# Measurement product with the superposition as stationary operand, and amplitudes turned by TensorE before the output layer

## The edit

In `meas` the operands are swapped: a 128x128 chunk of the superposition is stationary and all 512 columns of the weights move past it, so that one product takes 4 matmuls of 512 columns instead of 16 of 128. The result has the batch on the partitions. For `post`, which needs it the other way round, a new step `ampT` turns the amplitudes by four TensorE transposes to a bank, and ScalarE copies them to SBUF. The steps `ampT` of tiles 0 to 2 stand after `square` of the last tile and ahead of `post` of tile 0, the one of tile 3 after `out` of tile 1. `post` waits for the copy and reads it.

```diff
+    steps += [("ampT", bt) for bt in range(last)]
     steps += [("post", 0), ("pos", 0), ("amp", last), ("post", 1), ("pos", 1), ("norml", 0), ("out", 0), ("norml", 1), ("out", 1)]
-    return steps + [("post", 2), ("pos", 2), ("norml", 2), ("post", 3), ("pos", 3), ("out", 2), ("norml", 3), ("out", 3)]
+    return steps + [("ampT", last), ("post", 2), ("pos", 2), ("norml", 2), ("post", 3), ("pos", 3), ("out", 2), ("norml", 3), ("out", 3)]
...
+    if s == "ampT":
+        return [(("ampT", *a), "at_ready", 1)]
...
                         for k in range(KD):
-                            rhs = form(bt)[:, k, :] if q == 2 else S(bt)[:, q, k, :]
-                            for o in range(KD):
-                                mm = pe.matmul(bank(key)[:, o * P:(o + 1) * P], Ms[q][:, k, o * P:(o + 1) * P], rhs,
-                                               start=k == 0 and o == 0, stop=k == KD - 1 and o == KD - 1)
+                            lhs = form(bt)[:, k, :] if q == 2 else S(bt)[:, q, k, :]
+                            mm = pe.matmul(bank(key), lhs, Ms[q][:, k, :], start=k == 0, stop=k == KD - 1)
                         mm.then_inc(sem("tile_full"), 1)
+                if s == "ampT":
+                    (bt,) = a
+                    key = ("ampT", bt)
+                    begin(key)
+                    pe.wait_ge(sem("amp_ready"), bt + 1)
+                    for k in range(KD):
+                        mm = pe.transpose(bank(key)[:, k * P:(k + 1) * P], X[bt][:, 1024 + k * P:1024 + (k + 1) * P], idn[:])
+                    mm.then_inc(sem("tile_full"), 1)
                 if s == "post":
...
-                    pe.wait_ge(sem("amp_ready"), bt + 1)
+                    pe.wait_ge(sem("at_ready"), bt + 1)
                     begin(key)
                     for k in range(KD):
-                        mm = pe.matmul(bank(key), X[bt][:, 1024 + k * P:1024 + (k + 1) * P], Wp[:, k, :], start=k == 0, stop=k == KD - 1)
+                        mm = pe.matmul(bank(key), X[bt][:, k * P:(k + 1) * P], Wp[:, k, :], start=k == 0, stop=k == KD - 1)
...
+                if s == "ampT":
+                    (bt,) = a
+                    full(act, ("ampT", bt))
+                    act.activation(X[bt][:, 0:512], bank(("ampT", bt)), ACT.Copy).then_inc(sem("at_ready"), 1)
```

## What the kernel has to compute

```python
        norm = jnp.sqrt(jnp.sum(sup_r ** 2 + sup_i ** 2, axis=-1, keepdims=True) + 1e-08)
        sup_r = sup_r / norm
        sup_i = sup_i / norm
        mr = sup_r @ meas_Mr.T - sup_i @ meas_Mi.T
        mi = sup_r @ meas_Mi.T + sup_i @ meas_Mr.T
        amp = jnp.sqrt(mr ** 2 + mi ** 2)
        out = jax.nn.gelu(_ln(amp @ post_W.T + post_b, post_g, post_be), approximate=False)
```

## Where the time went without the edit

| what | value |
|---|---|
| median time | 736.21 us |
| profiled execution, its own time | 734.02 us |
| span in the trace | 732.2 us |
| PE busy over the span | 686.2 us (94%) |
| DVE busy over the span | 418.1 us (57%) |
| ACT busy over the span | 241.2 us (33%) |
| DVE busy, 709.0 to 719.8 us | 9.95 us |
| last measurement (tile 3) on PE | 693.43 to 705.96 us |
| last `post` on PE ends | 719.7 us |
| ScalarE's table load for tile 2's layer norm | at 720.80 us, 0.41 us after the gelu of tile 1 |
| last output DMA issued | 729.76 us |

### One profiled run, no edit

How to read it: one execution, slowest core, us unless ns; L and a number is a source line. 1 busy time by engine, 2 the same in 40 slices (tenths; PEclk the granted TensorE clock), 3 DMA queues, 4 the chain that set the end, 5 groups by cost and what they waited for, 6 DMA issues and landing times. The chain is left out here.

```text
span 732.2 us, 10154 instructions
## 1 busy us (share of the span) xinstructions
PE 686.2 (94%) x4280; PEld 534.5 (73%) x4280; DVE 418.1 (57%) x605; ACT 241.2 (33%) x345; POOL 130.6 (18%) x93
## 2 busy tenths in 40 slices
PE   6989999999999989988999999999989998999693
PEld 5768887878888877778946874687468746899571
DVE  4743352551123646594600298739873987398886
ACT  3561110211144746445311312431243124313323
POOL 1540050320257585606000000000000000000000
PEclk9999999999999999999999999999999999999897
DMA  7465246650033099960063610361047103810001
GB/s 259 146 252 196 99 172 230 199 241 20 1 115 117 36 265 220 230 173 2 9 280 104 241 58 1 123 222 58 0 170 333 57 1 119 316 82 1 1 1 58
DMA packets 19406, 95.34 MB, mean 130 GB/s; under 512 B 2320, under 2 KB 2576, under 8 KB 12832
## 3 DMA queue, kind: packets, MB, share of 16 engines
q1 hardware_dynamic: 16032, 82.61, 33.5%
q10 hardware_dynamic: 3328, 12.08, 4.1%
HBM read 74.74 MB, written 19.94 MB: 129 GB/s over the span
## 5 line engine op out<-in xcount | busy, mean ns | idle before, releaser
L555 PE MATMUL bank<-R_split 128*128 128x512 f32 x1008 | 232.4, 391 | 6.2 <-issue 3.3
L555 PEld LDWEIGHTS bank<-R_split 128*128 128x128 f32 x1008 | 188.2, 188 | 48.6 <-issue 9.6
L733 PE MATMUL bank<-R 128*128 128x256 f32 x768 | 168.6, 380 | 4.3 <-DVE R L1163 4.3
L733 PEld LDWEIGHTS bank<-R 128*128 128x128 f32 x768 | 144.7, 190 | 26.9 <-issue 6.2
L714 PE MATMUL bank<-R,ring 64*128 64x512 f32 x512 | 111.0, 591 | 0.0
L714 PEld LDWEIGHTS bank<-R,ring 64*128 64x128 f32 x512 | 49.2, 187 | 59.5 <-issue 59.4
L1301 POOL TENSOR_TENSOR R_split<-ring,R_split 128x1024 fp32r<-128x1024 f32 x17 | 43.5, 2580 | 121.8 <-ACT R_split L782 106.2
L1087 DVE COPY R<-bank 128x512 f32<-128x512 f32 x16 | 11.1, 692 | 62.0 <-PE bank L555 59.6
L927 ACT ACTIVATE R<-R,stc 128x256 f32<-128x256 f32 x32 | 16.6, 589 | 68.6 <-DVE R L1213 68.6
L904 ACT ACTIVATE sq<-bank 128x512 f32<-128x512 f32 x20 | 11.7, 587 | 76.3 <-PE bank L733 76.3
L1117 DVE TENSOR_REDUCE ring<-sq 128x16 f32<-128x256 f32 x32 | 13.5, 420 | 38.9 <-POOL sq L1317 38.9
(11 more groups left out here) (153 smaller groups left out, 789.6 us busy)
## 6 DMA issues: line engine op xcount, KB each, us to landing
R<-weight_sums SPq DMA_DIRECT2D x22, 1024.0 KB, 5.1
R<-in_wint SPq DMA_DIRECT2D x21, 1024.0 KB, 4.9
weight_sums<-R SPq DMA_DIRECT2D x20, 512.0 KB, 3.4
values<-R ACTq DMA_DIRECT2D x16, 512.0 KB, 2.6
R<-values SPq DMA_DIRECT2D x8, 1024.0 KB, 15.7
ring<-in_w2r SPq DMA_DIRECT2D x2, 1024.0 KB, 6.7
ring<-in_wv SPq DMA_DIRECT2D x2, 1024.0 KB, 7.5
ring<-in_w2i SPq DMA_DIRECT2D x2, 1024.0 KB, 7.4
```

Of the source, the lines that this page charges most:

```text
L555: mm = pe.matmul(dst, lhs[x], rhs[y], start=start and n == 0, stop=stop and n == 2)
L733: mm = pe.matmul(bank(key)[:, n * EC:(n + 1) * EC], A[:, q, k, at:at + P], wp_[place][:, n, k, :], start=k == 0 and n == 0, stop=k == KD - ...
```

## Expected

The prediction took VectorE to set the pace from about 655 us on, busy nearly without a gap to the end. It summed 5.0 + 1.2 + 0.6 = +6.8 us to 743.0 us, range 740.3 to 745.6.

## On the chip

The kernel now needs 1.5% more time.

The changed kernel takes 746.56 us (median of 4 runs, 745.64 to 748.18) against 736.02 us before on the same chip: a ratio of 1.015, 95% interval 1.0125 to 1.0176, 10.5 us slower. The forecast was 743.0 with a range up to 745.6: the direction was right, the size 3.7 us short.

The account below looks back on a forecast made before the run.

Parts of the forecast that it names:

- VectorE sets the pace and the swap buys nothing: From about 655 us on VectorE, not TensorE, sets the pace; the measurements of tiles 0 to 2 end ahead of their reads.
- this measurement would end 0.7 us sooner: Last measurement: ends some 0.7 us sooner, gaining nothing, as VectorE's first read stands behind the row norm ending at 706.79.
- the first product waits for ScalarE's last pass of the square: First output product: copies follow the last square, so it starts near 711.3 instead of 705.8; tile 0's `pos` moves +5.0 us.
- the forecast's rival: First copy slips in before the last `square` and four measurements each give back up to 1.5 us: about 733; faster 0.03.
- the last tile's copy costs 0.6 us ahead of the table load: Tile 3's copy stands between tile 1's gelu and the table load tile 2's layer norm waits for: +0.6 us.
- the price of the low clock: First output product, after TensorE idles 4 to 5 us: 1.7 us longer at the fallen clock, of which 1.2 is counted.
- The rival of the prediction: VectorE's chain of 654 to 706 us hangs on measurements; each gives back up to 1.5 us: about 733; faster 0.03.

## Afterwards

### Why the prediction was right in direction and too small

**The main cause.** The kernel became 10.5 us slower (ratio 1.015, 1.0125 to 1.0176) because the amplitudes now have to be turned and copied before the output product, and the copies stand in ScalarE's order behind the last tile's square. TensorE has the turned tiles in its banks at 709.4 us, ScalarE copies the first at 712.58, and the first output product starts at 713.26. TensorE idles 3.8 us meanwhile; 0.9 us after it has started again its granted clock falls to 0.50 (1.2 GHz), and the product takes 1.7 us longer than at full clock. VectorE, which has the product's bias add next in its own order, waits 6.73 us. With the copies of two tiles moved ahead of that square, and nothing else changed, the loss shrank from 10.5 to 3.6 us: the kernel took 740.28 us against 736.64 of the kernel before on the same chip. With the turning kept and the swap taken back it took 744.61 against 736.28; with the swap kept and the turning left out 736.16 against 736.64. So the loss belongs to the turning, 8.3 of the 10.5 us by these medians, and most of it to where the copies stand.

**That VectorE sets the pace and the swap buys nothing: right for the first three measurements, and not quite for the last.** The swap alone made no measurable difference (ratio 1.0004, 0.9979 to 1.0029). The three earlier measurements end ahead of the VectorE work that reads them in both forms. For the last measurement VectorE had little to spare: before the change ScalarE's copy of its product ended at 706.63 us, and VectorE read it at 706.82. In the changed kernel VectorE waited 0.76 us for that copy, and the copy 0.72 us for TensorE. The forecast also said that this measurement would end 0.7 us sooner; its own two lengths, 11.05 and 10.5 us, differ by 0.55.

**That the first product waits for ScalarE's last pass of the square: right, and sized right.** The first bias add came 3.08 us behind VectorE's first read of the last measurement before the change (706.82 to 709.90) and 9.89 us behind it after (708.85 to 718.74): 6.81 us more. With dummy products ahead of the wait, so that the clock stayed at 1.00 and only the wait was left, it came 8.18 us behind. So the wait costs 5.1 us and the low clock 1.7; 5.0 had been predicted for the wait. The copy did not slip in ahead of the square's last pass, as the forecast's rival had it: it started at 712.58, at the end of that pass.

**That the last tile's copy costs 0.6 us ahead of the table load: right.** From the first bias add to that table load the kernel before took 10.90 us (709.90 to 720.80) and the changed one 11.54 (718.74 to 730.28): 0.64. The copy itself brought no table load of its own, although it stands between a gelu and a reciprocal root. This agrees with the Trainium skill, "ScalarE: Activation LUTs", section "Table sets: the hidden batching unit", by which copy is a member of every set.

**The step that failed: the price of the low clock, counted once at 1.2 us instead of wherever TensorE waits.** For the first output product the forecast had worked out 1.7 us and counted 1.2 of them; the runs show the 1.7. It put the same price at nothing for the last output product, and it expected the last measurement sooner although that one starts behind a gap at the low clock. These three terms were too small or missing.

| term | predicted | measured in the trace |
|---|---|---|
| last measurement ends later for VectorE | 0 (gain of 0.7, hidden) | +0.7 (first read 54.5 to 55.2 us behind the first measurement's start) |
| wait of the first product for the copy | +5.0 | +5.1 |
| low clock in the first product | +1.2 | +1.7 |
| last tile's copy ahead of the table load | +0.6 | +0.6 |
| low clock in the last product, which starts late | 0 | +1.7 |
| sum, before rounding | +6.8 | +9.9 |

The last row was missed altogether. The last output product can't start before the last tile's copy, which stands behind two gelus, so TensorE idles 3.45 us ahead of it; the clock fell 0.9 us after it had started (a mean of 0.62 over 3.7 us), it took 5.37 us, and VectorE, done with the tile before, waited 1.64 us for it. The prediction had this wait in its order of steps but priced only the copy. It is the clock that costs the time, not the late start: in the trace of the kernel with two copies moved, the product stood behind the same 3.45 us, the clock stayed at 1.00, the product took 3.67 us, and VectorE did not wait for it. Two more runs show both sides. With dummy products in the two gaps, so that TensorE stayed busy, the kernel did more work and took 741.42 us against 736.64 before, and its trace was 3.5 us shorter than the changed kernel's from the first measurement to the end. With the last tile's turning alone moved ahead of the gelus, the stretch behind the first bias add went from 24.7 back to 22.3 us, its length before the change.

The first row: at full clock the swapped form is as cheap as forecast (the first two measurements took 20.76 us together, 10.4 each; 10.5 had been forecast). But the last measurement starts behind a gap of over 6 us, at the low clock, and in the swapped form the clock came back 5.8 us after its start where it had been 3.3 us in the kernel before, so that it took 13.38 instead of 12.53 us. Over six traces with the swapped form it took 12.2 to 13.4 us, and VectorE's first read came 0 to 0.7 us later than before; over two with the old form it took 12.45 and 12.53. Whether the swapped form delays the clock's return or chance does is not settled: in one of the six the clock came back 3.4 us after the start, as early as with the old form, and there the read came no later.

About 0.6 us of the 10.5 lie between the trace's 9.9 and the medians, within the scatter of runs.

**The rival of the prediction, that the measurements give back up to 1.5 us each: fell.** The swap alone gave 736.16 us against 736.64, where the rival had 733 for the whole change.

**What stays open.** With both moves made the kernel still took 738.37 us against 736.64 (ratio 1.0023, 1.0004 to 1.0042). In its trace 1.6 us are left: 0.4 ahead of VectorE's first read of the last measurement, where that measurement ran at the low clock, and 1.2 between this read and the first bias add. In that second part VectorE waited 1.13 us for the first output product, which starts behind the three tiles' transposes (710.18 to 711.65 us) where before it started behind the measurement itself. With only the copies of two tiles moved it is 1.1 us, and nothing ahead of the read. Medians and traces don't agree to better than 2 us. Keeping TensorE busy took 5.8 us off the loss by the medians and 3.5 by the traces, and the turning alone cost 8.3 by the medians and 10.4 by the traces.

### What to carry to other kernels

When a layout change adds a turn and a copy, follow the copy in the program order of the engine that makes it: here 0.6 us of work cost 5.1 us, since it stood behind a pass that waited for someone else, and two moved steps gave most of it back. Wherever a change makes TensorE wait for microseconds ahead of a product on the path, price that product at the low clock too, at each such place and not at the first alone. And a saving of TensorE time was worth nothing here, where VectorE came to the next read later than the product was done.

### What the hardware showed that was not expected

The same gap does not always lower the clock, and the clock can fall after the gap. Ahead of the last output product TensorE idled 3.45 us in the changed kernel and in the one with the earlier copies. In the first the clock was at 1.00 through the gap and fell 0.9 us after the product had begun, in the second it did not fall:

```profile
719.60:723.00 3.40, 0.00 (x0) 1.00 0.26 99
723.00:726.70 3.70, 3.66 (x8) 1.00 0.14 53
```

The product took 5.37 us in the one and 3.67 in the other. With the turning alone, in a gap of 4.04 us ahead of the first output product (711.35 us), the clock fell about 1 us before the product began and stayed low for most of it:

```profile
708.00:712.00 4.00, 0.66 (x1) 0.79 0.00 0
712.00:716.00 4.00, 4.00 (x6) 0.50 0.00 0
716.00:720.00 4.00, 4.00 (x9) 0.86 0.00 0
```

There the first two output products took 9.98 us, in the changed kernel 8.80, at full clock 7.03. The Trainium skill, "TensorE: Matmul & The Clock Gate", section "What's actually happening", says that the number of slow matmuls differs between runs of one kernel. No run here has two traces of one kernel; these are three kernels in which the same product stands behind nearly the same gap, and the number of slow records differs between them too. So a product of this size behind a gap of 3.4 to 4 us was worth 0 to 2.9 us here, not one figure.

Work added on an idle TensorE made this kernel faster: sixteen records more, a ratio to the kernel before of 1.0073 instead of 1.015, and 3.5 us less from the first measurement to the end.
